# Attention of the first two query tiles in two parts by key tiles

**Profile.** One profiled execution on the slowest core, in us unless ns is written; L12 is line 12 of the kernel. 1 busy time (PEld: TensorE's weight loads), 2 busy tenths in 40 slices (PEclk: granted clock), 3 DMA queues, 4 the chain that ended last, 5 costly groups with the idle time before them and its releaser, 6 DMA issues. The chain is left out here.

```text
span 511.5 us, 10932 instructions; the slowest of 8 cores (504.1 to 511.5 us)
## 1 busy us (share of the span) xinstructions
PE 418.0 (82%) x4145; PEld 303.0 (59%) x4145; DVE 308.6 (60%) x835; ACT 249.8 (49%) x563; POOL 82.7 (16%) x102
## 2 busy tenths in 40 slices
PE   6729999999965799789987688979999797777644
PEld 3316876777653357466774245668796785745324
DVE  6525457788453467878634658776779645582521
ACT  5462225766733145467672145555675652435211
POOL 5204000002555250000102010000004205002000
PEclk9955567999987568999998679979999995979556
DMA  7941000000010500000102101000000001000000
GB/s 173 303 155 57 1 2 2 3 3 2 28 53 27 172 2 4 27 3 2 29 1 79 52 2 29 3 1 2 3 1 3 28 1 53 26 2 2 1 0 7
DMA packets 11642, 17.18 MB, mean 34 GB/s; under 512 B 1934, under 2 KB 10427, under 8 KB 11442
## 3 DMA queue, kind: packets, MB, share of 16 engines
q1 hardware_dynamic: 11591, 16.48, 11.4%
HBM read 8.64 MB, written 0.07 MB: 17 GB/s over the span
## 5 line engine op out<-in xcount | busy, mean ns | idle before, releaser
L1153 DVE TENSOR_REDUCE mx<-ps 128x1 f32<-128x512 f32 (+1 forms) x208 | 126.3, 644 | 30.3 <-PE ps L828 28.8
L992 ACT ACTIVATE probs<-ps 128x512 f32<-128x512 f32 x208 | 115.2, 591 | 59.8 <-PE ps L846 58.4
L828 PE MATMUL ps<-k_rows,q_rows 96*128 96x512 bf16 (+1 forms) x208 | 80.1, 422 | 11.6 <-DVE mx L1153 9.4
L846 PE MATMUL ps<-q_rows,k_rows 128*128 128x128 bf16 x832 | 77.8, 233 | 7.7 <-ACT probs L992 6.2
L846 PEld LDWEIGHTS ps<-q_rows,k_rows 128*128 128x128 bf16 x832 | 60.3, 105 | 29.0 <-issue 10.7
L1270 DVE SCALAR_TENSOR_TENSOR hid<-hid,hid_x 128x640 f32<-128x640 f32 x50 | 40.8, 822 | 39.8 <-ACT hid L1034 35.1
L1388 POOL TENSOR_TENSOR rstd<-mv,half 128x1 f32<-128x1 f32 x29 | 16.3, 563 | 297.2 <-DVE mv L1219 253.7
L863 PE MATMUL ps<-probs,v_unit 128*32 128x128 f32 x1664 | 62.5, 289 | 1.5 <-ACT probs L992 1.3
L783 PE MATMUL ps<-hT,main 128*128 128x128 f32 x250 | 53.4, 298 | 5.6 <-ACT hT_tail L1014 4.5
L917 PE MATMUL ps<-main,hid 128*128 128x144 f32 x250 | 43.8, 329 | 12.9 <-DVE hid L1270 6.1
L863 PEld LDWEIGHTS ps<-probs,v_unit 128*32 128x32 f32 x1664 | 43.7, 114 | 14.2 <-issue 5.9
(11 more groups left out here) (172 smaller groups left out, 529.1 us busy)
## 6 DMA issues: line engine op xcount, KB each, us to landing
q_rows<-q_flat SPq DMA_DIRECT2D x39, 108.0 KB
k_rows<-k_flat SPq DMA_DIRECT2D x30, 108.0 KB
main<-in_main SPq DMA_DIRECT2D x1, 2666.0 KB, 18.2
main<-in_main SPq DMA_DIRECT2D x3, 720.0 KB, 8.0
ada<-in_ada SPq DMA_DIRECT2D x3, 432.0 KB
main<-in_main SPq DMA_DIRECT2D x4, 216.0 KB
q_rows<-mx_moving SPq DMA_DIRECT2D x34, 4.0 KB
ada<-in_ada SPq DMA_DIRECT2D x1, 288.0 KB
```

Source lines behind the costliest of these rows:

```text
L828: pe.matmul(bank[:, 0:tiles * P], q_rows[0:MROW, t, h], keys[0:MROW, 0:tiles, h], start=True, stop=True).then_inc(max_psum, 1)
L846: last = pe.matmul(bank[:, i * P:(i + 1) * P], k_rows[l % 2][:, kt, g * G + i], q_rows[:, t, g * G + i], start=True, stop=True)
L992: act.activation(flat(probs[:, n % RING]), ps[:, KEYB + bank % 2], ACT.Exp).then_inc(key_read, 1)
L1153: dve.tensor_reduce(mx[:, t, part, step[3]:step[3] + 1], scores[:, 0:width], AX.X, ALU.max).then_inc(max_read, 1)
```

**Timings so far.**

- median of 3 runs: 513.47 us (513.34 to 514.89)
- profiled execution's own time: 513.23 us
- its span, slowest core: 511.5 us (cores 504.1 to 511.5)
- PE busy: 418.0 us, 82%
- DVE busy: 308.6 us, 60%
- ACT busy: 249.8 us, 49%
- POOL busy: 82.7 us, 16%
- granted TensorE clock, mean of this core: 0.841

**Task.**

```python
for l in range(4):
    s1, sc1, g1, s2, sc2, g2 = split(silu(c) @ W_ada + b_ada, 6)
    h = norm(x) * (1 + sc1) + s1
    q, k, v = split_heads(h @ W_qkv + b_qkv)          # layers 1 and 3: q and k normalized by head
    x = x + g1 * (softmax(q @ k.T / 3) @ v @ W_proj + b_proj)
    h = norm(x) * (1 + sc2) + s2
    x = x + g2 * (gelu(h @ W_1 + b_1) @ W_2 + b_2)     # layer 2: top 2 of 4 experts, weighted
```

**Change tried.** In layers 0, 1 and 2 the first two query tiles, not only the first, are now in two parts, with key tiles 0 and 1 in the early part and 2 and 3 in the late one; layer 3 keeps its early part of three key tiles. Scores of a part with two key tiles share a PSUM bank by two heads, so that one reduction serves two heads. The matmuls for the early maxima (and for tiles not in parts) contract all 128 rows, where they contracted 96; the spare rows therefore must hold zeros, and in layers after the first a small transfer resets the two rows of maxima. Clearing the spare rows of `k_rows` and `q_rows` moves from ScalarE to six SBUF-to-SBUF transfers in the start's queue, and a wait for all six stands before the later weight loads and before the placing of key tiles of layer 0. The building of `spread` moves from VectorE to ScalarE, and `mx_parts` gets a buffer for each query tile.

```diff
-EARLY = NT - 1
-LATE_HEADS = NT // (NT - EARLY)
-PARTED = (1, 1, 1, 1)
+EARLY = (2, 2, 2, 3)
+PARTED = (2, 2, 2, 1)
 SOON, LATE = 0, 1
 
...
 
     if t >= PARTED[l]:
         return range(NT)
-    return range(EARLY, NT) if part == LATE else range(EARLY)
+    return range(EARLY[l], NT) if part == LATE else range(EARLY[l])
 
...
-def last_scores(l, t, part, hh):
-
-    last_head = (hh + 1) * HALF - 1
-    if t >= PARTED[l]:
-        return "max", l, t, last_head
-    return ("max_late", l, t, last_head // LATE_HEADS) if part == LATE else ("max_early", l, t, last_head)
+def scores_kind(l, t, part):
+
+    return "max" if t >= PARTED[l] else "max_late" if part == LATE else "max_early"
+
+
+def heads_a_bank(l, t, part):
+
+    return NT // len(key_tiles(l, t, part))
+
+
+def scored_heads(step):
+
+    l, t, n = step[1:]
+    part = SOON if step[0] == "max_early" else LATE
+    count = heads_a_bank(l, t, part)
+    return part, n * count, count
+
+
+def half_scores(l, t, part, hh):
+
+    n = HALF // heads_a_bank(l, t, part)
+    return [(scores_kind(l, t, part), l, t, hh * n + i) for i in range(n)]
+
+
+def part_of(l, t, kt):
+
+    return SOON if t < PARTED[l] and kt < EARLY[l] else LATE
 
 
...
         mx = sb("mx", [P, NT, 2, H])
-        mx_parts = sb("mx_parts", [P, 2, NH2, P], BF16)
+        mx_parts = sb("mx_parts", [P, NT, 2, NH2, 2 * HALF], BF16)
         mx_moving = sb("mx_moving", [2 * HALF, 2, NH2, P], BF16)
         taken = sb("taken", [P, 2, H])
...
 
+            def clear(rows):
+                for h in range(2):
+                    empty = W[MOE]["tail"][ONE + 1:ONE + 1 + P - PAIRS, 0:H * L // 4]
+                    part = rows[PAIRS:P, h * NT // 2:(h + 1) * NT // 2].rearrange("p t h q -> p (t h q)").bitcast(F32)
+                    sp.dma_start(part, empty).then_inc(rows_cleared, 16)
+
             def minus_rows(n):
-                sp.wait_ge(rows_cleared, 1 + 2 * n)
                 sp.dma_start(k_rows[n][MROW:KROWS].rearrange("p t h l -> p (t h l)").bitcast(F32),
                              a["minus_ones"]).then_inc(minus_in, 16)
 
+            first_ada(slice(0, 2 * C), ada_first)
             sp.dma_start(X[:, 0], a["x"][:, 0]).then_inc(x_first, 16)
-            first_ada(slice(0, 2 * C), ada_first)
             sp.wait_ge(tails_cleared, 1)
             load_qkv(0)
             sp.dma_start(X[:, 1:NT], a["x"][:, 1:NT]).then_inc(x_in, 16)
+            sp.wait_ge(tails_cleared, LAYERS - 1)
+            clear(k_rows[0])
+            clear(q_rows)
             first_ada(slice(2 * C, 6 * C), ada_in[0])
             load_rest(0)
-            minus_rows(0)
+            clear(k_rows[1])
             sp.dma_start(small[:], a["small"]).then_inc(small_in, 16)
+            sp.wait_ge(rows_cleared, 16 * 6)
+            for n in range(2):
+                minus_rows(n)
             load_ada(1)
             load_ada(2)
-            sp.wait_ge(tails_cleared, LAYERS - 1)
             load_qkv(1)
             load_rest(1)
             load_qkv(2)
@@ -711,18 +753,14 @@
                 kind, l = step[0:2]
                 if kind == "rows_q":
                     t = step[2]
-                    if l == 0:
-                        sp.wait_ge(rows_cleared, 4 if t else 2)
                     sp.wait_ge(key_read, use(KEY_BANKS, *step) + 1)
                     for j in range(SPLIT):
                         sp.dma_start(flat_rows(q_rows, t)[j::SPLIT],
                                      q_flat[:, no(*step) % 2]).then_inc(q_placed[t], 16)
-                    if (l, t) == (0, NT - 1):
-                        minus_rows(1)
+                    if l:
+                        sp.dma_start(q_rows[MROW:KROWS, t], k_rows[0][KROWS:2 * KROWS - MROW, 0]).then_inc(q_placed[t], 16)
                 if kind == "rows_k":
                     t = step[2]
-                    if l <= 1:
-                        sp.wait_ge(rows_cleared, 1 + 2 * l)
                     sp.wait_ge(max_read, use(MAX_BANKS, *step) + 1)
                     for i in range(SPLIT):
...
                 if kind in ("max", "max_early", "max_late"):
-                    t, h = step[2], step[3]
-                    keys = k_rows[l % 2]
+                    t = step[2]
+                    part, first_head, count = scored_heads(step)
                     bank = turned_bank(MAX_BANKS, MAXB, max_read, *step)
-                    if kind == "max_late":
-                        first_head = h * LATE_HEADS
-                        if h == 0:
-                            until_rows(l, NT, t)
-                        width = (NT - EARLY) * P
-                        for i in range(LATE_HEADS):
-                            last = pe.matmul(bank[:, i * width:(i + 1) * width], q_rows[0:MROW, t, first_head + i],
-                                             keys[0:MROW, EARLY:NT, first_head + i], start=True, stop=True)
-                        last.then_inc(max_psum, 1)
-                    else:
-                        tiles = EARLY if kind == "max_early" else NT
-                        if h == 0:
-                            until_rows(l, tiles, t)
-                        pe.matmul(bank[:, 0:tiles * P], q_rows[0:MROW, t, h], keys[0:MROW, 0:tiles, h],
-                                  start=True, stop=True).then_inc(max_psum, 1)
+                    kts = key_tiles(l, t, part)
+                    if step[3] == 0:
+                        until_rows(l, kts[-1] + 1, t)
+                    width = len(kts) * P
+                    rows = MROW if kind == "max_late" else P
+                    for i in range(count):
+                        last = pe.matmul(bank[:, i * width:(i + 1) * width], q_rows[0:rows, t, first_head + i],
+                                         k_rows[l % 2][0:rows, kts[0]:kts[-1] + 1, first_head + i], start=True, stop=True)
+                    last.then_inc(max_psum, 1)
                 if kind == "max_rows":
                     t, part, hh = step[2:]
                     pe.wait_ge(max_split, no("max_split", *step[1:]) + 1)
                     take(ACT_BANK, act_read, *step)
-                    pe.transpose(ps16[:, ACTB, 0:P], mx_parts[:, part, hh], identb[:]).then_inc(max_rows, 1)
+                    pe.transpose(ps16[0:2 * HALF, ACTB, 0:P], mx_parts[:, t, part, hh], identb[:]).then_inc(max_rows, 1)
                 if kind == "exp":
                     t, g, kt = step[2:]
...
             act.activation(sT[:], cT[:, 0:2], ACT.Exp, scale=-1.0).then_inc(silu_exp, 1)
-            def clear(rows):
-                spare = rows[P // 2:P].rearrange("p t h q -> p (t h q)").bitcast(F32)
-                act.activation(spare, zero[P // 2:P].broadcast_to([P // 2, spare.shape[1]]), ACT.Copy).then_inc(rows_cleared, 1)
-
-            act.wait_ge(zero_made, 1)
-            clear(k_rows[0])
-            clear(q_rows[:, 0:1])
             act.wait_ge(presets, 1)
+            act.wait_ge(ident_made, 1)
+            for i in range(SPLIT):
+                placed = spread[:, :, i * SPLIT * HD:(i + 1) * SPLIT * HD]
+                last = act.activation(placed, identb[0:FLAT, 0:FLAT].rearrange("p (r a) -> p a r", a=PACK), ACT.Copy)
+            last.then_inc(spread_made, 1)
             for step in order["ACT"]:
                 kind, l = step[0], step[1]
...
                     n, bank = no(*step), use(KEY_BANKS, *step)
                     act.wait_ge(key_psum, bank + 1)
                     if n >= 2:
                         l0, t0 = queried[n - 2][1:]
-                        act.wait_ge(q_placed[t0], 16 * SPLIT * (l0 + 1))
+                        act.wait_ge(q_placed[t0], queries_used(l0))
                     act.activation(q_flat[:, n % 2], ps16[0:FLAT, KEYB + bank % 2, 0:H * P // PACK],
                                    ACT.Copy).then_inc(key_read, 1)
 
...
                     n = use(MAX_BANKS, *step)
-                    t, scores = step[2], ps[:, MAXB + n % 2]
+                    t = step[2]
+                    part, first_head, count = scored_heads(step)
+                    width = len(key_tiles(l, t, part)) * P
+                    scores = ps[:, MAXB + n % 2, 0:count * width].rearrange("p (h k) -> p h k", h=count)
                     dve.wait_ge(max_psum, n + 1)
-                    if kind == "max_late":
-                        heads = slice(step[3] * LATE_HEADS, (step[3] + 1) * LATE_HEADS)
-                        dve.tensor_reduce(mx[:, t, LATE, heads], scores.rearrange("p (h k) -> p h k", h=LATE_HEADS), AX.X,
-                                          ALU.max).then_inc(max_read, 1)
-                    else:
-                        part, width = (SOON, EARLY * P) if kind == "max_early" else (LATE, L)
-                        dve.tensor_reduce(mx[:, t, part, step[3]:step[3] + 1], scores[:, 0:width], AX.X,
-                                          ALU.max).then_inc(max_read, 1)
+                    dve.tensor_reduce(mx[:, t, part, first_head:first_head + count], scores, AX.X, ALU.max).then_inc(max_read, 1)
```

(51 more changed lines are left out.)

**Predicted.** Three places were to decide: the start of layer 0, bound by the first key rows' transfer, and the passages to layers 1 and 2. 513.5 + 4 (late start) - 12 (passages) + 3 (merges) = 508.5, taken as 508 us, range 499 to 517.

**Effect.** Run time went up by 15.7%.

The changed kernel takes 593.82 us (592.51 to 596.98) against 513.65 us: 1.157 of the time before, interval 1.151 to 1.163, so 80 us slower. The page of the changed kernel: busy times, then the span in 40 slices of 14.8 us, a digit being tenths.

The account below looks back on a forecast made before the run.

Parts of the forecast that it names:

- the rate of the clears: Start of layer 0: 2.3 MB of clears in the transfer queue at 311 GB/s take 7.4 us.
- the worst case that it named: Clears at half rate or every later weight slipping: layer 0 10 us late, passages give 6, about 520 us; slower 0.22.
- The second half of the same step: Start of layer 0: later weights wait for the clears to land, first key rows near 41 instead of 34 us.
- The gain of the parts: Passages to layers 1 and 2 give 12 us, merges cost 3, first maxima without key tile 2 about 3.
- the passages: Into layers 1 and 2: early part starts some 12 us sooner with four units, gaining 6 us each, 12 in all.
- the added merges: A second merge of two partial outputs costs about 1 us in each of three layers, 3 in the sum.
- not waiting for key tile 2: Layer 0: the first maxima no longer wait for key tile 2, worth about 3 us.

**Why the prediction was wrong.**

**Main cause.** The kernel went from 513.65 to 593.82 us, where 508 was forecast, because each clearing transfer has 47 rows and moved at the pace of one of the 16 DMA engines: a DMA share of 0.06 and 27 GB/s between 30 and 40 us, with every compute engine idle. The placing of the first spread key tile, which needs all clears, went on at 100.80 us. With each clear cut into 15 and 32 rows, the same bytes, it went on at 31.25 us, and the kernel took 524.25 us. That one property of the transfer's shape costs 69.6 us of the 80.2.

The Trainium skill has the rule, in DMA: Bandwidth & Descriptors, section "Why a DMA increments its semaphore by 16 and not by 1": a transfer uses the largest number of engines up to 16 that divides the slowest dimension of both sides; 47 is prime, so one. By that rule 15 and 32 rows use 15 and 16 engines; the trace agrees, with a share of 6.4% of the 16 engines for the 47 rows and of 91.4% after the cut.

**The failed step: the rate of the clears.** The prediction saw that the clears enter the queue ahead of the later weights and the first key rows, and that the kernel waits there. It then priced 2.3 MB at the 311 GB/s of a stretch of weight loads, 7.4 us, with key rows near 41 us and the first stage some 4 us late. From the first clear's issue to the end of the wait it took 93.6 us (7.23 to 100.80), the key rows were used at 125.02 us, and the first maxima came 89.9 us late (127.25 in place of 37.37). Even the worst case that it named, half that rate and 520 us, was far from 27 GB/s and 593.82 us. The rate of a stretch of loads was taken for that of a transfer of another shape.

**The second half of the same step.** Even cut into 15 and 32 rows the clears moved at 157 GB/s, half the rate assumed, and the kernel holds the later weights, and the first key rows behind them, until they have landed. The key rows were used at 55.72 us in place of 34.03. So the bad case that the prediction named, clears at half the rate and layer 0 10 us late, had the rate of the cut clears, but their first maxima came 20.6 us late (57.95 in place of 37.37). With the clears back on ScalarE, the first transfers in their old order and the first exponential free of one wait it took 502.88 us, 21.4 us below the 524.25 us of the cut clears. These 21.4 us are for the clears in the queue together with the waits and the order that came with them; no run takes them apart. On ScalarE the later clears were not the last wait of the start in the kernel before: they end at 32.41 us, ahead of the first key rows, which VectorE used at 34.03.

```profile
26.15 3.61 ACT L966 ACTIVATE k_rows<-zero 64x4096 f32<-64x4096 f32 x1
...
29.67 2.74 ACT L966 ACTIVATE q_rows<-zero 64x3072 f32<-64x3072 f32 x1
```

**The gain of the parts: near in size by luck, and in another place.** The prediction booked 12 us of gain in the passages from layer 0 to 1 and from 1 to 2, less 3 us for the added merges, and 3 us in layer 0 for not waiting for key tile 2. The new parts did gain 9.35 us (533.6 us with the old parts, 524.25 us with the new, clears cut in both). But the point that moved is in layer 0. The first maxima came 1.85 us sooner (57.95 in place of 59.80), and from them to the first exponential's score matmuls (the second set of score matmuls, which have the maxima in them) it took 9.5 us in place of 17.9, for which the prediction had nothing. Behind these matmuls the span ends 454 to 457 us later on the slowest core in all six kernels traced, old parts or new, early start or late.

Why that stretch is shorter is shown in part only. The first half of the heads needs four reductions of two heads over two key tiles in place of eight of one head over three, and its maxima are turned into rows 4.0 us after the first maxima in place of 9.7. But the scheduler also put 10.9 us of TensorE's matmuls for the modulation into this stretch with the old parts, and behind it with the new. No run separates the two.

**The passages gave little in sum.** The early maxima of layer 1 do come sooner: 97.5 us after the first exponential in the changed kernel (234.43 less 136.93) against 116.2 before (171.20 less 54.97). Yet the last keys of layer 1 come 129 to 135 us after it with the new parts and 132 to 133 with the old. From there to the last keys of layer 2 the new parts take 112 to 115 us against 116 to 117, and from there to those of layer 3 172 to 174 against 170. So some 1 to 5 us are gained and 2 to 4 given back, on single traces. That the passages are worth nothing does not follow: with the new parts the modulation's 10.9 us were done there too. With the clears cut, TensorE was busy 120.0 of the 129.2 us from the first exponential to the last keys of layer 1, against 115.4 of 131.7 with the old parts. What takes the extra time in layer 2 was not tried; the second merge, for which the prediction had 1 us a layer, and the added transfers are candidates.

**The other way round.** With the start of before and the new parts the time was 511.31 us, no change from before, because TensorE stood 6.08 us ahead of the first exponential's matmuls for a small transfer of layer 1's rows of -1. With that wait moved behind them, 502.88 us, 1.8% less than before. What the parts are worth shows only if that point is free.

The account, each kernel against the kernel before measured beside it: the changed kernel takes 80.2 us more, with the clears cut it takes 12.6 more (524.25 against 511.67), and with the clears back on ScalarE and the exponential freed 9.6 less (502.88 against 512.53). That makes 67.6 us for the single engine, 22.2 for the clears in the queue with their waits and order, and 9.6 gained by the parts. The three add up to the 80.2 because they are steps from one kernel to the next, so the sum proves nothing of its own; against the changed kernel directly the first two steps are 69.6 and 21.4.

**What to carry to other kernels.**

A transfer is priced by its own shape: look for a DMA share of 0.06 in the windows, and choose row counts that spread over the engines; 47 rows cut into 15 and 32 saved 69.6 us. Before moving work off an engine into a queue, see whether that queue is what the stage waits for. And place a gain by a landmark: here the time from the first exponential to the end hardly differed between six kernels, so what brought that event forward counted. But check what work crossed the landmark; here the scheduler had moved 10.9 us of TensorE's work behind it.

**What the runs showed that was not expected.**

- Sixteen engines did not give sixteen times the rate of one: the clears of 15 and 32 rows in 8 KB packets moved at 157 GB/s at a DMA share of 0.91, against 27 GB/s at 0.06, and a packet took some 0.76 us in place of 0.31. Weight loads moved 311 GB/s in the kernel before and 338 in the changed one, at a share of 1.02 and 1.04.
- The clears on one engine went along with long issues: in the changed kernel SyncE stood 21.20 us on the issue of two clears and then 14.20 us on that of one load of modulation weights, where most of its issues take 0.3 to 1 us. So a load that might have used all engines was issued late as well. One issue behind the later weights took 5.77 us too, so it is not only a single engine's queue that does this; the cause was not tried.
- In the changed kernel the granted clock fell to 0.50, that is 1.2 GHz, once TensorE had become idle in the gap, and was 0.50 still from 120 to 140 us with TensorE busy 4.10 and 7.25 us of 10. No lasting cost of the longer gap shows in these traces: behind the first exponential the span ends 454.3 us later with a wait of TensorE of 78.9 us in the start, and 456.5 us later with one of 9.1 us before the change.
